# Reordering a two-convolution kernel: both row halves of a channel group back to back, and DMA issues spread over three queues

**Profiler page.** One profiled execution on the slowest core, in us unless ns is written; L12 is line 12 of the kernel. 1 busy time (PEld: TensorE's weight loads), 2 busy tenths in 40 slices (PEclk: granted clock), 3 DMA queues, 4 the chain that ended last, 5 costly groups with the idle time before them and its releaser, 6 DMA issues.

```text
span 108.9 us, 1188 instructions
## 1 busy us (share of the span) xinstructions
PE 62.0 (57%) x386; PEld 23.9 (22%) x386; DVE 41.9 (38%) x80; ACT 25.3 (23%) x55; POOL 56.6 (52%) x103
## 2 busy tenths in 40 slices
PE   5999200399590199999600699996008999200000
PEld 2344000135220133334100223332004554000000
DVE  5979989100108996111010032110810379700000
ACT  0620000003000691233300050331700478400000
POOL 8973079000008898879861000250299779997000
PEclk9999955559998559999997559999955799965555
DMA  1999999999530130685356400025496537887510
GB/s 34 251 248 213 207 173 180 192 186 176 116 52 0 12 61 18 112 171 138 103 136 133 124 5 0 0 59 149 110 184 151 136 78 230 237 237 228 134 26 0
DMA packets 13703, 13.61 MB, mean 125 GB/s; under 512 B 3328, under 2 KB 11760, under 8 KB 13680
## 3 DMA queue, kind: packets, MB, share of 16 engines
q1 hardware_dynamic: 8896, 7.82, 32.7%
q0 software_dynamic: 2848, 3.87, 16.8%
q10 hardware_dynamic: 1952, 1.84, 8.3%
HBM read 7.62 MB, written 5.89 MB: 124 GB/s over the span
## 4 chain that ended last, share of the span: by engine, by line
PE 28%; DMA 21%; issue 13%; POOL 11%; ACTq 7%; SPq 5%; ACT 4%; DVE 1%
PE ps_a L486 21%; DMA bands<-filter_table 12%; POOL out_dram L196 11%; PE ps_b L528 6%; ACTq L151 4%; DMA filter_table<-table_sb 4%; DMA taps<-sign_words 3%; SPq L157 3%; ACTq L138 2%; DMA sign_words<-sg 2%; SPq L182 1%; ACT L413 1%; ACT table_sb L413 1%; ACT sg L445 1%; DVE y_sb L378 1%
## 5 line engine op out<-in xcount | busy, mean ns | idle before, releaser
L486 PE MATMUL ps_a<-x_t,bands 64*64 64x512 f32 x256 | 32.1, 656 | 15.8 <-DMA bands<-filter_table 10.4
L528 PE MATMUL ps_b<-taps,w_band 128*128 128x512 fp8e4 (+1 forms) x64 | 17.8, 433 | 14.2 <-issue 7.4
L196 POOL DMA_DIRECT2D out_dram<-y_sb x40 | 20.2, 513 | 7.4 <-DVE y_sb L378 7.4
L378 DVE STREAM_TRANSPOSE y_sb<-y_cols 128x256 f32<-128x256 f32 x32 | 12.2, 427 | 20.1 <-ACT y_cols L452 19.7
L486 PEld LDWEIGHTS ps_a<-x_t,bands 64*64 64x64 f32 x256 | 10.6, 151 | 36.2 <-issue 25.0
L445 ACT ACTIVATE sg<-ps_a 128x512 fp8e4<-128x512 f32 x16 | 8.6, 591 | 35.3 <-PE ps_a L486 35.3
L321 DVE STREAM_TRANSPOSE x_t<-x_raw 128x2016 f32<-128x2016 f32 x4 | 14.4, 3604 | 5.3 <-DMA x_raw<-in_x_dram 5.3
L452 ACT ACTIVATE y_cols<-ps_b,scale 128x512 f32<-128x512 f32 x16 | 10.7, 687 | 20.8 <-PE ps_b L528 12.2
L165 POOL DMA_DIRECT2D sign_words<-sg x14 | 7.7, 550 | 14.5 <-DVE sg L370 14.4
L528 PEld LDWEIGHTS ps_b<-taps,w_band 128*128 128x128 fp8e4 x64 | 6.5, 108 | 23.5 <-issue 11.8
L249 POOL COPY x_edge<-x_raw 128x144 f32<-128x144 f32 x4 | 1.2, 302 | 19.6 <-DMA x_raw<-in_x_dram 19.6
(11 more groups left out here) (37 smaller groups left out, 26.8 us busy)
## 6 DMA issues: line engine op xcount, KB each, us to landing
x_raw<-in_x_dram SPq DMA_DIRECT2D x24, 128.0 KB, 5.2
out_dram<-y_sb POOLq DMA_DIRECT2D x40, 64.0 KB, 2.2
taps<-sign_words SPq DMA_DIRECT2D x16, 128.0 KB, 3.2
out_dram<-y_sb SPq DMA_DIRECT2D x24, 64.0 KB, 2.5
x_raw<-in_x_dram ACTq DMA_DIRECT2D x8, 128.0 KB, 6.5
sign_words<-sg SPq DMA_DIRECT2D x30, 32.0 KB
bands<-filter_table ACTq DMA_DIRECT2D x8, 64.0 KB
bands<-filter_table POOLq DMA_DIRECT2D x8, 64.0 KB, 9.2
```

Of the source, the lines that this page charges most:

```text
L196: eng.dma_start(bass.AP(out.tensor, (q * (CO // COQ) * H + t * S + 4 * gp) * W, [[CO * H * W, B], [H * W, CO // COQ], [1, 4 * W]]), y_sb[3 ...
L378: nc.vector.transpose(y_sb[:, h, :, tq, 2 * g:2 * g + 2].rearrange("p c r (t j k) -> p t c r j k", j=2, k=4)[:, :, :, :, j], y_cols[:, b % ...
L486: last = nc.tensor.matmul(ps_a[a][s % 2][64 * u:64 * u + 64, :], bands[rows, 2 * G + u, dr, :, dc], x_t[rows, G, dc:dc + NT, TH * h + dr:T ...
L528: last = nc.tensor.matmul(bank[:, :, o], w_band[:, MAIN, w], taps[:, h, GB - 1 - g, col].rearrange("k (t j i) -> k t j i", t=TH, j=NT)[:, ...
```

**Old kernel.**

| what | value |
|---|---|
| median of three runs | 110.62 us |
| the profiled execution's own time | 110.68 us |
| its span | 108.9 us |
| TensorE busy | 62.0 us (57%) |
| VectorE busy | 41.9 us (38%) |
| ScalarE busy | 25.3 us (23%) |
| GpSimd busy | 56.6 us (52%), most of it the issue of DMAs |
| DMA | 13.61 MB, mean 125 GB/s |

**Computes.**

```
y  = depthwise_conv(x, 9x9 gaussian, padding 4)      # the blur, one filter for each channel
y  = y / blur(ones)                                  # division by the filter's mass inside the image
xa = sign(y)
bw = mean(|w|) * sign(w)                             # one mean for each output channel
out = conv(xa, bw, 3x3, padding 1)                   # 16 channels to 16 channels, (16, 16, 64, 64) float32
```

**Patch.** The steps are put in another order, (h, G) = (0,0), (1,0), (0,1), (1,1), (0,2), (0,3), (1,2), (1,3), on all engines, and the second convolution begins only after all eight blur steps (EARLY is gone, SEAM has six banks). The x loads of (0, 1) go from ScalarE's queue to GpSimd's. GpSimd no longer clears pads; VectorE does, group 0 ahead of `turn(0)`, the rest after `ones()`. `turn(0)` now stands ahead of `ones()`, `flips()` ahead of `turn(1)`, and the scales of the weights after `turn(3)`. ScalarE's queue takes half of the sign stores of every step (`send_signs`), the taps of the step before the last, and a quarter of the last stage of output; SyncE's and GpSimd's queues take half each of stages 0 to 2, and three eighths each of the last. In x_t the images and the two channels are interleaved (`i u` order): the transposes write without steps, and the matmul reads every other float. `norm` alternates between the two column halves of TensorE.

```diff
--- before.py
+++ after.py
...
@@ -121,23 +122,35 @@
...
-        EARLY = group(0, 0)
-        SEAM = group(0, 1) + group(0, 2)
+        SEAM = group(0, 0) + group(0, 1) + group(0, 2)
...
+        ORDER = [(0, 0), (1, 0), (0, 1), (1, 1), (0, 2), (0, 3), (1, 2), (1, 3)]
...
-            return h * GROUPS + G
...
+            return ORDER.index((h, G))
...
+        def stored(s):
+            return (16 * 4, 16 * 4) if s < STEPS - 1 else (16 * 6, 16 * 2)
...
+                                  [[C * H * W, B], [S * W, NT], [1, RQ * W]])
+                          ).then_inc(x_loaded_pool if (G, a) == (0, 1) else x_loaded[G], 16)
...
+        QUARTERS = [(q, tb) for q in range(COQ) for tb in range(2)]
...
-            for q in share:
...
+            for q, tb in share:
...
@@ -208,32 +221,28 @@
...
+            for s, (h, G) in enumerate(ORDER):
+                sp.wait_ge(signs_ready, s + 1)
+                store_signs(sp, h, G, 0)
+                if s == 0:
+                    sp.wait_ge(slots_zeroed, 32)
+                elif s < STEPS - 1:
+                    load_taps(sp, *ORDER[s - 1])
+            store_wrap_above(sp, *ORDER[-1], signs_stored)
+            load_taps(sp, *ORDER[-1])
+            for h, gp in STAGES[:-1]:
+                store_stage(sp, h, gp, QUARTERS[:4], sp_stored)
+            store_stage(sp, *STAGES[-1], QUARTERS[:3], sp_stored)
...
             nc.gpsimd.memset(table_sb[:, S // 2:], 0.0).then_inc(table_zeroed, 1)
+            for sr in range(2):
+                for u in range(2):
+                    load_x(pool, 0, 1, sr, u)
             nc.gpsimd.memset(x_edge[:, :, :, :, :, :].rearrange("p g e t r q -> p (g e t r q)"), 0.0
...
-            pool.wait_ge(edges_zeroed, 1)
-            nc.gpsimd.memset(x_raw[0:32, :, 0].rearrange("p g r w -> p g (r w)"), 0.0).then_inc(pads_zeroed, 1)
-            nc.gpsimd.memset(x_raw[32:64, :, NT].rearrange("p g r w -> p g (r w)"), 0.0).then_inc(pads_zeroed, 1)
...
@@ -242,9 +251,9 @@
...
+                wait_x(pool, G)
+                pool.wait_ge(pads_zeroed, 4 if G == 0 else 8)
...
-                    pool.wait_ge(pads_zeroed, 4)
...
@@ -255,14 +264,12 @@
             nc.gpsimd.memset(zeros[:, :], 0.0).then_inc(zeros_ready, 1)
+            nc.gpsimd.memset(w_rows[:, :, :, :, :, :].rearrange("c r q k w m -> c (r q k w m)").bitcast(f32), 0.0
+                             ).then_inc(w_rows_zeroed, 1)
             edges(1)
...
             load_bands(pool, 3)
-            edges(2)
-            nc.gpsimd.memset(w_rows[:, :, :, :, :, :].rearrange("c r q k w m -> c (r q k w m)").bitcast(f32), 0.0
-                             ).then_inc(w_rows_zeroed, 1)
-            edges(3)
             pool.wait_ge(zeros_ready, 1)
@@ -270,17 +277,21 @@
...
+            def store_wraps(s):
+                pool.wait_ge(signs_ready, s + 1)
+                store_wrap_above(pool, *ORDER[s], wraps_stored)
+                store_wrap_below(pool, *ORDER[s])
+
+            edges(2)
+            store_wraps(0)
+            store_wraps(1)
+            edges(3)
             pool.wait_ge(w_signs_placed, 16)
...
+            store_wraps(2)
...
+            store_wraps(3)
...
+            for s in range(4, STEPS - 1):
+                store_wraps(s)
+            pool.wait_ge(signs_ready, STEPS)
+            store_wrap_below(pool, *ORDER[-1])
+            for h, gp in STAGES[:-1]:
+                store_stage(pool, h, gp, QUARTERS[4:], pool_stored)
+            store_stage(pool, *STAGES[-1], QUARTERS[3:6], pool_stored)
...
@@ -311,19 +322,24 @@
...
+
+            def clear_pads(groups):
+                for a in range(2):
...
             def turn(G):
-                dve.wait_ge(x_loaded[G], 16 * 8)
...
-                nc.vector.transpose(x_t[:, G, 1:NT].rearrange("p j t (u i) -> p (j t) i u", u=2),
+                wait_x(dve, G)
+                dve.wait_ge(pads_zeroed, 4 if G == 0 else 8)
+                nc.vector.transpose(x_t[:, G, 1:NT],
                                     x_raw[:, G, :, :, PAD1:W - PAD1].rearrange("p t r (j q) -> p j (t r) q", q=S)
...
-                    nc.vector.transpose(x_t[:, G, e * NT].rearrange("p t (u i) -> p t i u", u=2), x_edge[:, G, e].rearrange("p t r q -> p t (r q)")
+                    nc.vector.transpose(x_t[:, G, e * NT], x_edge[:, G, e].rearrange("p t r q -> p t (r q)")
...
@@ -381,30 +398,25 @@
...
+            clear_pads(slice(0, 1))
+            turn(0)
             ones()
-            turn(0)
+            clear_pads(slice(1, GROUPS))
+            flips()
             turn(1)
+            divide(0)
+            divide(1)
+            turn(2)
+            divide(2)
+            turn(3)
             weight_scales()
-            flips()
...
+            for s in range(3, STEPS):
+                divide(s)
+            for b, bank in enumerate(BANKS):
                 turn_back(b, *bank)
...
-            for sr in range(2):
-                for u in range(2):
-                    load_x(act_e, 0, 1, sr, u)
...
+            def send_signs(s):
+                act_e.wait_ge(signs_ready, s + 1)
+                store_signs(act_e, *ORDER[s], 1)
...
@@ -452,27 +468,26 @@
...
+            take_signs(0)
+            take_signs(1)
+            send_signs(0)
             place_weight_signs()
...
+            for s in range(2, STEPS):
+                take_signs(s)
+                if s == 2:
+                    send_signs(1)
+                send_signs(s)
+            load_taps(act_e, *ORDER[-2])
...
+            for b in range(len(BANKS)):
                 scale_sums(b)
...
+            store_stage(act_e, *STAGES[-1], QUARTERS[6:], act_stored)
...
@@ -486,7 +501,7 @@
...
-                                x_t[rows, G, dc:dc + NT, TH * h + dr:TH * h + dr + TH, B * u:B * u + B].rearrange(
+                                x_t[rows, G, dc:dc + NT, TH * h + dr:TH * h + dr + TH, u::2].rearrange(
                                     "p j t i -> p t j i"),
...
-                for u in range(2):
-                    for i, (dr, dc) in enumerate([(dr, dc) for dr in range(2) for dc in range(2)]):
+                for i, (dr, dc) in enumerate([(dr, dc) for dr in range(2) for dc in range(2)]):
+                    for u in range(2):
                         last = nc.tensor.matmul(
...
             warm_up()
...
+            for s in range(1, STEPS):
+                blur(s)
             pe.wait_ge(w_band_loaded, 16)
             pe.wait_ge(taps_loaded[0], 16 * PAIRS)
-            for b, bank in enumerate(EARLY):
+            for b, bank in enumerate(SEAM):
                 bank_sums(b, *bank)
...
             pe.wait_ge(taps_loaded[1], 16 * PAIRS)
```

More of the change, by code:

```diff
@@ L191, in store_stage @@
             eng.wait_ge(y_turned, 2 * (last + 1))
-            for q in share:
[L193 to L200, removed]
+            for q, tb in share:
+                for tq in range(2):
+                    t = TH * h + 2 * tb + tq
+                    eng.dma_start(
+                        bass.AP(out.tensor, (q * (CO // COQ) * H + t * S + 4 * gp) * W,
+                                [[CO * H * W, B], [H * W, CO // COQ], [1, 4 * W]]),
+                        y_sb[32 * q + tb:32 * q + 32:2, h, :, tq, 4 * gp:4 * gp + 4].rearrange(
+                            "i c r w -> i c (r w)")).then_inc(done, 16)
         @block.sync
@@ L210, in _ @@
                                 load_x(sp, G, a, sr, u)
[L211 to L227, removed]
+            for s, (h, G) in enumerate(ORDER):
[10 more added lines that the diff above has]
+            store_stage(sp, *STAGES[-1], QUARTERS[:3], sp_stored)
+            sp.wait_ge(sp_stored, 16 * (3 * 8 + 6))
         @block.gpsimd
@@ L365, in weight_scales, with divide @@
                                         ).then_inc(scale_ready, 1)
-            def divide(h, G):
-                dve.wait_ge(signs_taken, 2 * step(h, G) + 2)
+            def divide(s):
+                h, G = ORDER[s]
+                dve.wait_ge(signs_taken, 2 * s + 2)
                 pair = sg[:, h, 2 * G:2 * G + 2].bitcast(i32)
@@ L382, in turn_back @@
                     ).then_inc(y_turned, 1)
+            clear_pads(slice(0, 1))
+            turn(0)
             ones()
-            turn(0)
+            clear_pads(slice(1, GROUPS))
+            flips()
             turn(1)
-            weight_scales()
-            flips()
-            turn(2)
-            divide(0, 0)
-            turn(3)
-            for G in range(1, GROUPS):
-                divide(0, G)
-            divide(1, 0)
-            divide(1, 1)
-            for b, bank in enumerate(EARLY):
+            divide(0)
[3 more added lines that the diff above has]
+            turn(3)
+            weight_scales()
+            for s in range(3, STEPS):
+                divide(s)
+            for b, bank in enumerate(BANKS):
                 turn_back(b, *bank)
-            divide(1, 2)
-            divide(1, 3)
-            for b, bank in enumerate(SEAM + LATE):
-                turn_back(len(EARLY) + b, *bank)
```

(19 more changed lines are left out.)

68 lines of the change are left out of this document (24 added, 44 removed).

**After the run.** The kernel now needs 15.3% less time.

The changed kernel takes 95.18 us (median of 4 runs, 93.23 to 95.81) against 111.08 for the kernel before: ratio 0.847, interval 0.829 to 0.865. The profiled execution took 93.23 us for a span of 91.5.

What follows compares the result with a forecast made beforehand. TensorE's idle gaps, from loading and waits for taps, and the closing store queue bound the kernel. Blurs to 51.6, taps 57.5, stores from 64.7, SyncE's 19.3 to 84.0, plus 5.8: span 89.8, plus 1.8: 91.6 us, range 88 to 96.

Steps and rivals of the forecast that it cites:

- Loads: Start: table store 0.7 us earlier than 6.02, moving the first blur to 20.2 and x of group 2 to 32.3.
- I cost it at nothing: x of (0,1) behind GpSimd's first memset: a few us later at no cost, since data may come as late as 16.
- Turns: Transposes into x_t on VectorE: written without steps, 1.13 ns a column, so a turn takes 3.3 us, not 4.9.
- Rival (a): Transposes into x_t stay at 1.72 ns a column, wraps of step 5 come 2.1 us later: 93.7 us; chance 0.20.
- Blurs: Eight blur steps on TensorE from 20.2, 3.43 us each at the upper clock, without long gaps, ending at 51.6.
- Rival (d): Blur matmuls: reading every other float slows them, bound 1.8 times; at 2 times, 121 us; chance 0.04, 0.03 over the bound.
- First wait: Before the second convolution: GpSimd's wraps of step 5 land at 53.7, taps follow, TensorE idles 5.9 us until 57.5.
- The end: Output stores: SyncE's 30 issues take 19.3 us to 84.0, plus 5.8: span 89.8.
- SyncE is last: Output stores: SyncE issues 30 at 0.644 us, to 84.0; GpSimd issues faster (0.55 for a wrap) and is free earlier.
- the 5.8 us behind SyncE's last issue: End of span: 5.8 us after SyncE's last store issue, as in the kernel before (103.08 to 108.9).
- Rival (c): Output stores are bound by transfer, slices not above 237 GB/s; at 190 GB/s 22 us, 94.4 us; chance 0.06.

Runs made afterwards that it cites:

- the order alone: Kernel before with only the step order (and VectorE's and GpSimd's work order) changed; queues, layout and x loads as before: 99.53 us against 109.72.
- the memset first: Changed kernel with GpSimd's memset of x_edge ahead of its four x loads instead of behind them: 93.15 us, ratio 0.845 to the kernel before.
- the wraps run: Changed kernel with GpSimd's x_edge memset ahead of the x loads and step 0's wraps ahead of group 2's edge copies: 90.73 us, ratio 0.825.
- sharing undone: Changed kernel with signs, wraps, taps and output stores issued on their earlier queues (stores 24 SyncE, 40 GpSimd): 99.07 us, ratio 0.902.
- SyncE 24, GpSimd 32: Changed kernel with output stores dealt 24 SyncE, 32 GpSimd, 8 ScalarE instead of 30, 30, 4: 95.66 us, ratio 0.875.
- GpSimd ends early: Changed kernel with output stores dealt 28 SyncE, 24 GpSimd (none of the last stage), 12 ScalarE: 90.41 us, ratio 0.824.
- joined: Changed kernel with memset first, step 0's wraps first, w_band behind step 4's wraps, and stores 28 SyncE, 24 GpSimd, 12 ScalarE: 88.40 us, 0.808.

**Why the prediction was right, and where it was not.**

The times are us from the span's start, of the changed kernel's first profile.

| step | forecast | measured |
|---|---|---|
| table store issued | 5.3 | 6.86 |
| first blur | 20.2 | 22.45 |
| x of group 2 landed | 32.3 | 31.4 |
| a turn | 3.3 us | 3.08 us |
| last blur ends | 51.6 | 54.93 |
| wraps of step 5 issued | 51.3 | 52.35 |
| second convolution | 57.5 | 59.68 |
| stage 0 stored from | 64.7 | 67.02 |
| SyncE's last issue | 84.0 | 87.34 |
| span; execution | 89.8; 91.6 | 91.5; 93.23 |

The mechanism was right: the four steps of groups 0 and 1 ran without waiting for x of group 2, one wait for taps went, and the run with the order alone shows that this carries most of the gain. The forecast was 1.6 us under the profiled execution and 3.6 under the median. That it came so close is in part luck, as the paragraph on the end says.

**Loads.** "I cost it at nothing" failed for the x loads on GpSimd. The data were in time: turn(0) began at 8.37. What I missed is the memset queued behind them, which moved by 2.2 us and held up VectorE's copies: the table went out 1.56 later than forecast. The row was there to read: ten copies of 9 to 72 columns on 16 partitions had taken 2.59 us, with GpSimd's memset beside them. With the memset first the first blur began at 19.85, 1.1 us sooner than before. But with the x loads left on ScalarE's queue (the order alone) it began at 19.94, so nothing shows that the shorter row of that queue, for which I had put 0.7 us, helped. The Trainium skill ("SBUF — State Buffer", Who interferes with whom) says that VectorE's copies in a two-port mode and GpSimd share a port pair that one holds for a whole instruction. The runs agree (1.12 us without the memset, 2.04 to 4.11 beside it), though no row shows the mode of the copies, and they add that GpSimd's issuing of DMAs did not block them.

**Turns.** Right: 1.06 ns a column against the 1.13 taken, and the run with the layout undone, which changes the write and not the read of the transposes, shows that the write is what costs. Rival (a) is out. (The 1.8 us that the text gives for it is 2.1 in the rival's own sum.)

**Blurs.** Rival (d) was true in small. Reading every other float costs 5% at the upper clock (0.45 against 0.43 us for four), some 1.3 us over seven steps. I had put nothing in the sum, and its price at 1 to 1.8 times as a range. The Trainium skill ("Advanced Engine Details and Errata", Memory Cachelines) asks for at least two hits on a line, and this read has them. That such a read costs nothing, as the forecast took it, the trace denies at the upper clock and bears out at the lower (0.85 us in both layouts).

**First wait.** The order of GpSimd's row was right to 1.1 us, and the wraps run shows that it set the gap. The step behind it was wrong. The taps of step 5 went out 3.4 us behind the wraps of step 5, not 2.4, and it was SyncE's own queue that stood ahead of them:

```profile
53.63 0.78 SPq L195 DMA_DIRECT2D taps<-sign_words  x2
...
54.45 1.21 SPq L170 DMA_DIRECT2D sign_words<-sg  x2
```

SyncE waited 2.7 us, until 53.63, for the wraps of step 4, whose issue had ended at 50.15. Then it issued the taps of step 4, two sign stores of step 6 and, 0.1 us behind these, the taps of step 5; in front of those the profile shows no wait. The forecast had no such stores ahead of these taps, and the wraps of step 5 were not the last to release them.

**The end.** "SyncE is last" was true and did not matter. The step that failed is the 5.8 us behind SyncE's last issue, which took that issue for the bound. In the fourteen profiles the span ends 1.9 to 10.1 us behind SyncE's last issue and 8.5 to 10.0 behind GpSimd's. Some of them:

| kernel | SyncE's last | GpSimd's last | span |
|---|---|---|---|
| before | 103.08 | 99.98 | 108.9 |
| after | 87.34 | 82.42 | 91.5 |
| sharing undone | 87.29 | 88.47 | 97.4 |
| SyncE 24, GpSimd 32 | 85.83 | 84.25 | 94.2 |
| GpSimd ends early | 86.87 | 80.72 | 89.2 |
| joined (86.21 us) | 82.53 | 75.87 | 84.4 |

That the number came out is luck of two kinds. The two queues end nearly as far apart as before (3.1 us there, 4.9 here), so a bound on the wrong one still lands near. And two errors cancel: SyncE's last issue came 3.3 us later than forecast (2.3 of them at the start of its row, 1.0 because 30 stores took 20.3 us and not 19.3), while the end stood only 4.2 us behind it, not 5.8. The chain of the kernel before had ended on GpSimd's stores (11% of its span), and I had reasoned past it from the later of two issue rows:

```profile
87.90 12.08 POOL out_dram L196 x24
```

Rival (c) is out for the changed kernel: its slices reach 269 GB/s, above the 237 that the rival took for the most, the last bytes move 3.0 us before the end, and with fewer stores on GpSimd the same bytes end sooner. Why the end lags GpSimd's last issue by some 9 us, no row shows. In twelve profiles the DMA engines move nothing in the last 2.5 to 8.0 us (read in steps of half a microsecond), and GpSimd's stores land 2.3 us after their issue in the median. In the two with 24 stores on GpSimd the engines move bytes until 0.5 us before the end, and there the lag of 8.5 us need not be GpSimd's. The cause stays open.

**What to carry over.**

When two queues issue the last stores, read which one the chain names, and test it by moving stores from one to the other; the queue that issues last need not be the one that the end waits for. An instruction inserted in a queue moves all behind it: ask of each of those what it shares with other engines. A change in layout is paid or repaid elsewhere (here 1.6 us less in a turn, 5% more in each matmul), and here it was worth 2 us in the new order and nothing in the old. When queues wait on each other, look at what stands in the issuing queue ahead of the DMA that matters: here two sign stores did.

**What was not expected of the hardware.**

GpSimd's stores cost 0.504 us each to issue (15.13 us for 30) and SyncE's 0.64 to 0.69 (15.45 for 24, 20.54 for 30), but the end comes 8.5 us or more behind GpSimd's last issue, while 1.9 us are enough behind SyncE's. A float32 matmul reading with a step of two floats is 5% slower at 2.4 GHz (0.45 us against 0.43 for four) and not at 1.2 (0.85 in both). Ten small copies on VectorE took 1.12 us beside GpSimd's issuing of DMAs and 2.04 to 4.11 beside a memset on GpSimd.
